# Fold stage of a transformer layer: earlier load issue, seven result buffers, quarter sums on GpSimd

## The edit

Loads of step n + 2 are issued in step n, and the first ones ahead of the constants. The result buffers `fob` go from four to seven. Stores of the operands of step n are issued in step n + 1. The 84 operands are given to the steps at 7/8 and then 5/2 a step, where it was 3/4 and then 2, so that they end in step 55 and not in step 62. The sums of quarters move from VectorE to GpSimd, each made one operand before it is used. The work on the gate and the memory moves from ahead of the fold into steps 3 to 11. The first normalisation, two columns' worth in a step, is done one in a step in steps 55 to 62.

```diff
 def norms(s):
     for gi in range(12):
-        if gi % 6 in (2, 3):
+        if gi % 6 in (2, 3) or gi == 0:
             continue
...
-    fob = [at(f"fob{i}", O_RG + 16384 + 2048 * i, 1024, BF16) for i in range(4)]
+    fob = [at(f"fob{i}", O_RG + 10240 + 2048 * i, 1024, BF16) for i in range(7)]
...
-            return min(84, (m - 2) * 3 // 4 if m < 32 else 22 + 2 * (m - 31))
+            return min(84, (m - 2) * 7 // 8 if m < 32 else 25 + 5 * (m - 31) // 2)
...
     def sync_prog(e):
+        sync_fold_load(e, 0)
+        e.dma_start(out=b1s[:], in_=b1_in[:]).then_inc(ld_b1, 16)
+        sync_fold_load(e, 1)
         e.dma_start(out=idn[:], in_=idn_in[:]).then_inc(ld_const, 16)
...
-    def sync_fold(e, n):
+    def sync_fold_load(e, n):
         if n < NI:
             if n >= 3:
                 e.wait_ge(p_w1, n - 2)
...
+    def sync_fold(e, n):
+        if n < 62:
+            sync_fold_load(e, n + 2)
...
-        for i in fold_time(n + 3 if n > 0 else 3):
+        for i in fold_time(n + 2):
             if i % 7 == 0:
...
-        for i in fold_time(n - 2):
+        if n == 34:
+            for idx in range(8):
+                sync_wm(e, idx)
+        for i in fold_time(n - 1):
             sync_fo(e, i)
-        if n == 63:
-            for i in list(fold_time(62)) + list(fold_time(63)):
-                sync_fo(e, i)
...
     def scalar_prog(e):
-        e.wait_ge(ld_const, 16 * 7)
-        e.activation(gt[:], gt[:], AF.Sigmoid).then_inc(a_gate, 1)
...
+        if n == 3:
+            e.wait_ge(ld_const, 16 * 6)
+            e.activation(gt[:], gt[:], AF.Sigmoid).then_inc(a_gate, 1)
...
             if j >= 3:
-                e.wait_ge(d_fsum, 4 * it + j - 2)
-            if i >= 4:
-                e.wait_ge(st_fo[i % 4], 16 * (i // 4))
+                e.wait_ge(p_fsum, 4 * it + j - 2)
+            if i >= 7:
+                e.wait_ge(st_fo[i % 7], 16 * (i // 7))
...
     def vector_fold(e, n):
...
-            if j == 3:
-                e.tensor_tensor(a22, a21, a22, op=OP.add).then_inc(d_fsum, 1)
-            elif j == 4:
-                e.tensor_tensor(a21, a11, a21, op=OP.subtract).then_inc(d_fsum, 1)
-            elif j == 5:
-                e.tensor_tensor(a11, a22, a11, op=OP.subtract).then_inc(d_fsum, 1)
-            elif j == 6:
-                e.wait_ge(d_fsum, 4 * it + 3)
-                e.tensor_tensor(a12, a12, a11, op=OP.subtract).then_inc(d_fsum, 1)
             if i >= 1:
                 vector_flo(e, i - 1)
...
+        if n == 3:
+            e.wait_ge(ld_const, 16 * 6)
+            e.tensor_copy(idb[:], idn[:]).then_inc(d_const, 1)
...
+        if 4 <= n < 12:
+            vector_mz(e, n - 4)
+        if 55 <= n < 63:
+            vector_norm(e, 0, n - 55)
...
+        for i in fold_time(n):
+            if i % 7 in (2, 3, 4, 5):
+                gpsimd_fsum(e, i // 7, i % 7 + 1)
...
+    def gpsimd_fsum(e, it, j):
+        f = fsb[it % 2]
+        a11, a21 = f[:, 0:512], f[:, 512:1024]
+        a12, a22 = f[:, 1024:1536], f[:, 1536:2048]
+        e.wait_ge(d_fl, 7 * it + (1, 1, 2, 3)[j - 3])
+        if j > 3:
+            e.wait_ge(p_fsum, 4 * it + j - 3)
+        if j == 3:
+            e.tensor_tensor(a22, a21, a22, op=OP.add).then_inc(p_fsum, 1)
...
```

More of the change, by code:

```diff
@@ L322, in _build_nc @@
     ld_const = sem("ld_const")
+    ld_b1 = sem("ld_b1")
     d_const = sem("d_const")
@@ L340, in _build_nc @@
     d_vs = sem("d_vs")
-    d_fsum = sem("d_fsum")
+    p_fsum = sem("p_fsum")
     a_fh = sem("a_fh")
     d_fl = sem("d_fl")
-    st_fo = [sem(f"st_fo{i}") for i in range(4)]
+    st_fo = [sem(f"st_fo{i}") for i in range(7)]
     ld_ps = sem("ld_ps")
@@ L462, in sync_prog @@
         e.dma_start(out=boT[:], in_=bo_in[:]).then_inc(ld_const, 16)
-        e.dma_start(out=b1s[:], in_=b1_in[:]).then_inc(ld_const, 16)
         e.dma_start(out=b2T[:], in_=b2_in[:]).then_inc(ld_const, 16)
@@ L523, in sync_fold @@
             sync_bn(e, 0, j)
-        if n == 34:
-            for idx in range(8):
-                sync_wm(e, idx)
         if n == 46:
@@ L543, in sync_fo @@
         w, c = i // 28, i // 7 % 4
-        e.dma_start(out=ws[w][EMIT[i % 7][0], :, c, :], in_=fob[i % 4][:]
-                    ).then_inc(st_fo[i % 4], 16)
+        e.dma_start(out=ws[w][EMIT[i % 7][0], :, c, :], in_=fob[i % 7][:]
+                    ).then_inc(st_fo[i % 7], 16)
     def sync_bn(e, blk, j):
@@ L574, in sync_weights @@
         if k == 0 and u in (0, 1, 2):
[L575 to L579, removed]
+            for j in range(7):
+                e.wait_ge(st_fo[j], 16 * uses(28 * (w + 1), 7, j))
+        if q == 1:
+            for j in range(7):
+                e.wait_ge(st_fo[j], 16 * uses(84, 7, j))
         if k == 0 and u in (6, 8):
@@ L851, in scalar_fold @@
             if j >= 3:
-                e.wait_ge(d_fsum, 4 * it + j - 2)
-            if i >= 4:
-                e.wait_ge(st_fo[i % 4], 16 * (i // 4))
-            e.copy(fob[i % 4][:, 0:512],
+                e.wait_ge(p_fsum, 4 * it + j - 2)
+            if i >= 7:
+                e.wait_ge(st_fo[i % 7], 16 * (i // 7))
+            e.copy(fob[i % 7][:, 0:512],
                    fsb[it % 2][:, qt * 512:qt * 512 + 512]).then_inc(a_fh, 1)
@@ L1095, in vector_prog @@
         e.memset(ones[:], 1.0).then_inc(d_const, 1)
[L1096 to L1116, removed]
         for n in range(64):
             vector_fold(e, n)
-        vector_flo(e, 83)
         for idx in range(9, 16, 2):
@@ L1137, in vector_flo @@
         e.wait_ge(a_fh, i + 1)
-        e.tensor_tensor(fob[i % 4][:, 512:1024],
+        e.tensor_tensor(fob[i % 7][:, 512:1024],
                         fsb[it % 2][:, qt * 512:qt * 512 + 512],
-                        fob[i % 4][:, 0:512], op=OP.subtract).then_inc(d_fl, 1)
+                        fob[i % 7][:, 0:512], op=OP.subtract).then_inc(d_fl, 1)
     def vector_fold(e, n):
@@ L1148, in vector_fold @@
         e.wait_ge(ld_w2[n % 3], 16 * (n // 3 + 1))
+        if n == 0:
+            e.wait_ge(ld_b1, 16)
         if c == 0:
@@ L1158, in vector_fold @@
             f = fsb[it % 2]
-            a11, a21 = f[:, 0:512], f[:, 512:1024]
-            a12, a22 = f[:, 1024:1536], f[:, 1536:2048]
             if j == 0 and it >= 8:
@@ L1167, in vector_fold @@
                                     ).then_inc(d_vs, 1)
-            if j == 3:
-                e.tensor_tensor(a22, a21, a22, op=OP.add).then_inc(d_fsum, 1)
-            elif j == 4:
-                e.tensor_tensor(a21, a11, a21, op=OP.subtract).then_inc(d_fsum, 1)
-            elif j == 5:
-                e.tensor_tensor(a11, a22, a11, op=OP.subtract).then_inc(d_fsum, 1)
-            elif j == 6:
-                e.wait_ge(d_fsum, 4 * it + 3)
-                e.tensor_tensor(a12, a12, a11, op=OP.subtract).then_inc(d_fsum, 1)
             if i >= 1:
                 vector_flo(e, i - 1)
+            if i == 83:
+                vector_flo(e, 83)
         if 5 <= n < 37 and n % 4 == 1:
             vector_bn(e, 0, n // 4 - 1)
+        if n == 3:
+            e.wait_ge(ld_const, 16 * 6)
+            e.tensor_copy(idb[:], idn[:]).then_inc(d_const, 1)
+            e.tensor_copy(nmb[:], nmf[:]).then_inc(d_const, 1)
+            e.wait_ge(a_gate, 1)
+            e.tensor_scalar(gm[:], gt[:], -1.0, 1.0, op0=OP.mult, op1=OP.add
+                            ).then_inc(d_const, 1)
+        if 4 <= n < 12:
+            vector_mz(e, n - 4)
+        if 55 <= n < 63:
+            vector_norm(e, 0, n - 55)
         if n == 40:
@@ L1187, in vector_fold, with vector_mz @@
                 vector_slot(e, s, 0, 168)
+    def vector_mz(e, j):
+        t = mzt[:, 257 * j:257 * j + 257]
+        e.tensor_scalar(mzt[:, 257 * j:257 * j + 256],
+                        mzt[:, 257 * j:257 * j + 256],
+                        gt[:, j // 2:j // 2 + 1], None, op0=OP.mult
+                        ).then_inc(d_mz, 1)
+        e.wait_ge(d_mz, 3 * j + 1)
+        e.tensor_copy(mzh[:, 258 * j:258 * j + 257], t).then_inc(d_mz, 1)
+        e.wait_ge(d_mz, 3 * j + 2)
+        e.tensor_tensor(mzl[:, 258 * j:258 * j + 257], t,
+                        mzh[:, 258 * j:258 * j + 257], op=OP.subtract
+                        ).then_inc(d_mz, 1)
     def vector_bn(e, blk, j):
@@ L1785, in gpsimd_fold @@
                 gpsimd_slot(e, s, 0, 168)
+    def gpsimd_fsum(e, it, j):
[7 more added lines that the diff above has]
+            e.tensor_tensor(a22, a21, a22, op=OP.add).then_inc(p_fsum, 1)
+        elif j == 4:
+            e.tensor_tensor(a21, a11, a21, op=OP.subtract).then_inc(p_fsum, 1)
+        elif j == 5:
+            e.tensor_tensor(a11, a22, a11, op=OP.subtract).then_inc(p_fsum, 1)
+        else:
+            e.tensor_tensor(a12, a12, a11, op=OP.subtract).then_inc(p_fsum, 1)
     def gpsimd_conv(e, gi, k, c):
```

## What the kernel has to compute

```python
# x: 16 sequences of 2048 tokens, 1024 features, float32
x = x + attn(layernorm(x), Wq, Wk, Wv, Wo, bo, betas, mem, z)   # 4 heads of 256, causal,
                                                              # gated with a memory term
xn = layernorm(x).reshape(8, 4096, 1024)                       # a group is one core's tokens
h1 = einsum('gmh,goh->gmo', xn, W1) + b1[:, None, :]            # 4096 inner features
h2 = einsum('gmo,gho->gmh', h1, W2) + b2[:, None, :]            # nothing nonlinear in between
x = x + h2.reshape(x.shape)
```

## Where the time went without the edit

| | before |
|---|---|
| time, median of 3 runs | 3076.17 us |
| lowest and highest run | 3071.42, 3246.23 us |
| time of the profiled execution | 3071.02 us |
| span of the slowest core, profiled | 3069.5 us |
| spans of the cores | 3047.5 to 3069.5 us |
| TensorE busy | 2750.8 us (90%) |
| VectorE busy | 1786.1 us (58%) |
| ScalarE busy | 1280.1 us (42%) |
| GpSimd busy | 1689.8 us (55%) |
| DMA | 519.50 MB, mean 169 GB/s |

### Profiler output for the unedited kernel

One profiled execution on the slowest core, in us unless ns is written; L12 is line 12 of the kernel. 1 busy time (PEld: TensorE's weight loads), 2 busy tenths in 40 slices (PEclk: granted clock), 3 DMA queues, 4 the chain that ended last, 5 costly groups with the idle time before them and its releaser, 6 DMA issues.

```text
span 3069.5 us, 49971 instructions; the slowest of 8 cores (3047.5 to 3069.5 us)
## 1 busy us (share of the span) xinstructions
PE 2750.8 (90%) x14805; PEld 1487.4 (48%) x15056; DVE 1786.1 (58%) x2389; ACT 1280.1 (42%) x2417; POOL 1689.8 (55%) x1268
## 2 busy tenths in 40 slices
PE   6778778999996889998897999999989999988899
PEld 2333333444443666666344444444446777644344
DVE  4445475545514788787476775454136665655863
ACT  2223224425323555556333325244246666643332
POOL 4552125528523577676787767265223434477985
PEclk9898889999998999999998999999999999999999
DMA  5656856765875434333745779747752131265546
GB/s 148 181 169 189 206 158 204 224 204 178 248 212 180 136 114 152 108 118 118 236 145 164 224 221 250 229 146 225 206 172 97 63 118 43 90 198 166 170 143 216
DMA packets 184313, 519.50 MB, mean 169 GB/s; under 512 B 20336, under 2 KB 36976, under 8 KB 160368
## 3 DMA queue, kind: packets, MB, share of 16 engines
q1 hardware_dynamic: 184048, 516.30, 55.4%
HBM read 357.79 MB, written 158.43 MB: 168 GB/s over the span
## 4 chain that ended last, share of the span: by engine, by line
PE 61%; DVE 13%; issue 10%; DMA 10%; POOL 2%; ACT 2%; SPq 2%; DVEq 1%; ACTq 0%; POOLq 0%
PE pb L1609 13%; PE pb L1611 13%; PE pb L1607 13%; PE pb L1669 8%; DMA w2f<-w2t 6%; PE pb L1720 3%; PE pb L1723 3%; PE pb L1726 3%; DVE g L1410 2%; DVE mx L1450 2%; DVE fob L1138 1%; DVE s L1300 1%; DMA psb<-wot 1%; DVE s L1430 1%; PE pb L1622 1%
## 5 line engine op out<-in xcount | busy, mean ns | idle before, releaser
L1607 PE MATMUL pb<-op,wrg 128*128 128x512 bf16 x1690 | 648.7, 384 | 35.2 <-POOL op L1790 20.3
L1611 PE MATMUL pb<-op,wrg 128*128 128x512 bf16 x1695 | 650.2, 384 | 2.2 <-issue 0.4
L1609 PE MATMUL pb<-op,wrg 128*128 128x512 bf16 x1693 | 649.9, 384 | 2.4 <-issue 0.5
L1877 POOL TENSOR_TENSOR pt<-s,pt 128x512 bf16<-128x512 f32 (+1 forms) x320 | 370.6, 1163 | 427.8 <-ACT s L1078 424.5
L1790 POOL TENSOR_TENSOR op<-g,op 128x512 bf16<-128x512 f32 x272 | 392.2, 1454 | 189.3 <-ACT op L1026 189.2
L1524 PE MATMUL pb<-w2b,w1r 128*128 128x512 bf16 x1506 | 366.4, 404 | 118.7 <-POOL w2b L1781 104.7
L1669 PE MATMUL pb<-hbq,hbk 128*128 128x512 bf16 (+3 forms) x1838 | 392.4, 350 | 5.3 <-issue 0.8
L1720 PE MATMUL pb<-hbv,pt 128*128 128x257 bf16 x1088 | 296.8, 273 | 41.3 <-DVE mix L1471 23.7
L1524 PEld LDWEIGHTS pb<-w2b,w1r 128*128 128x128 bf16 x1536 | 156.1, 103 | 328.5 <-issue 171.1
L1723 PE MATMUL pb<-hbv,pt 128*128 128x256 bf16 x1088 | 297.9, 274 | 0.0
L1726 PE MATMUL pb<-hbv,pt 128*128 128x257 bf16 x1088 | 295.9, 272 | 0.0
(11 more groups left out here) (142 smaller groups left out, 4536.3 us busy)
## 6 DMA issues: line engine op xcount, KB each, us to landing
wrg<-ws SPq DMA_DIRECT2D x140, 1024.0 KB, 6.5
ws<-fob SPq DMA_DIRECT2D x84, 256.0 KB, 5.1
v_s<-vo SPq DMA_DIRECT2D x64, 257.0 KB, 4.4
hbv<-v_s SPq DMA_DIRECT2D x8, 2056.0 KB, 10.1
w1f<-w SPq DMA_DIRECT2D x32, 512.0 KB, 6.1
w2f<-w2t SPq DMA_DIRECT2D x64, 256.0 KB, 6.5
bnt<-x SPq DMA_DIRECT2D x32, 512.0 KB, 6.6
g<-xt SPq DMA_DIRECT2D x32, 512.0 KB, 9.9
```

The costliest lines, as they stand in the source:

```text
L1607: e.matmul(acc[:], lh, rh, start=(fresh and c == 0), stop=False, skip_group_check=True)
L1609: e.matmul(acc[:], lh, rl, start=False, stop=False, skip_group_check=True)
L1611: inst = e.matmul(acc[:], ll, rh, start=False, stop=(c == 3), skip_group_check=True)
L1877: e.tensor_tensor(pt[X % 4][:, 512 + q0:1024], sb[x % NS][:, q0:512], pt[X % 4][:, q0:512], op=OP.subtract).then_inc(p_lo, 1)
```

## Expected

Late weight loads, queued behind SyncE's wait for VectorE, were taken to bound the fold; start, steps and evictions summed to its end near 413 instead of 485 us, so 3076 - 72 = 3004, rounded to 3000 us, range 2975 to 3035.

## Measured

New time over old: 0.9597, so faster.

| | before | after |
|---|---|---|
| time, median | 3076.17 us | 2962.27 us |
| lowest and highest run of after | | 2960.53, 2963.97 us |
| ratio to before, 95% interval | | 0.9597 [0.9511, 0.9683] |
| span of the slowest core, profiled | 3069.5 us | 2960.3 us |
| VectorE busy | 1786.1 us | 1789.6 us |

The kernel became some 4% faster (3.7% by the two medians of the table). The fold ends 114 us earlier on the slowest core, 110 us by the median of the cores, and that is the whole gain; nothing behind it moved by more than a few microseconds.

What follows compares the result with a forecast made beforehand.

Steps and rivals of the forecast that it cites:

- main mechanism: Fold: weights arrive late behind SyncE's wait for VectorE's low halves; loads two steps ahead and seven buffers remove it from their front.
- one that was too short: The evictions in the fold: 10 us in the sum of the stage.
- What bounds the fold: Fold: late weights, not matmuls, set the pace; SyncE stood 268 us before result stores, waiting for VectorE's low halves.
- The start: Start of the fold: constants' chain leaves VectorE's head, TensorE starts at about 14 us, 11 sooner.
- The first 32 steps: First half of the fold: 32 steps of 6.0 us each.
- The floor from the transfers: Whole fold: 78 MB at some 250 GB/s when full, so 310 us at the least.
- The eviction and steps 32 to 54: Middle of the fold: 10 us for the evictions, 23 steps of 6.3 us with two and a half operands each.
- The last nine steps: End of the fold: 9 steps of 5.8 us, shortened by spreading the first normalisation.
- The sums on GpSimd: Fold: VectorE loses sums of 2.29 us; GpSimd gains them on top of 2.23 and 1.49 us a step, under 5.3.
- strongest counter-case: Fold: GpSimd and VectorE slow each other, transfers fill, steps stay 7 us, only the start won: about 3060; within 2%: 0.28.

## Review

### Why the forecast was right, and where it was too small

The forecast was 3000 us, range 2975 to 3035, faster by over 2% with 0.70. It was faster by some 4%, at 2962 us, below the range: 114 us gained against some 75. Direction and main mechanism were right; most terms of the sum were too long, and one that was too short hid a part of that.

**The main cause** of the gain is the order in which SyncE issues the transfers of the fold. With this order alone, and everything else of the kernel before kept, the time fell from 3072 to between 2993 and 3001 us, some 79 of the 110 us. About half of it is the distance: loads of weights issued two steps ahead, not one, are worth 41 us there, and 36 us in the changed kernel when undone alone (2998 against 2962 us). They are won mostly in steps 0 to 31, which took TensorE 214 us before and 168 with this order, 6.9 and 5.4 us a step; with the new order but loads one step ahead they took 203 us. The rest, 35 us, comes from loading the operand pieces a step later and storing results a step earlier. It is won mostly in steps 34 to 54, 132 us before and 106 with it. In the kernel before SyncE stood there up to 8.9 us ahead of a piece with finished stores behind it; that this wait was the reason is argued from the trace, and which of the two moves did it was not tried. The other 30 us or so of the gain are some 13 at the start and 21 in the last ten steps, less 6 that steps 34 to 54 gave back.

**What bounds the fold.** The forecast said that late weights set the pace, behind SyncE's wait for VectorE's low halves. Right: SyncE's wait ahead of the result stores fell from 268 to 150 us, and it was 217 us again with the loads one step ahead. The matmuls came to run nearly without a gap, at a granted clock of 0.97 over the fold.

**The start.** Said: TensorE starts 11 us sooner, at 14. It started at 11.4 us instead of 26.4 on the slowest cores, 13.5 us sooner by the median. The kernels with the old order of the constants all began the first low half at 23 us, those with the new one at 10 us.

**The first 32 steps.** Said: 6.0 us a step, on the ground that the transfers would be near full. This is the term that was mis-sized most: on the slowest core they took 169 us, 5.3 us each, which accounts for 23 of the 42 us by which the stage's end was missed (413 forecast, 371 measured). The floor from the transfers was computed rightly, 310 us for 78 MB at 250 GB/s, and it lies below the 340 us that the matmuls need. But the forecast then set the step above both floors, 4.9 us from the transfers and 5.3 from the matmuls, as if the two got in each other's way. They hardly did: from 50 to 100 us a step took 5.2 us with the transfers at a share of 0.87, and from 200 to 300 us, at a share of 0.99 and 239 GB/s, it still took 5.3 us.

**The eviction and steps 32 to 54.** Said: 10 us for the eviction and 6.3 us a step with two and a half operands. On the slowest core the two steps with the eviction took 25 us, some 15 more than two others, so this term was too short by 5; the steps themselves came to 5.6 us. Together 144 us where 155 were forecast. The forecast's direction, that more operands a step take some back, was right, with a size of 6 us: at two a step TensorE took 103.6 us for steps 34 to 54, the matmuls' own time, against 109.3. With two and a half operands and the sums back on VectorE it was 103.6 us as well, so the loss takes both the pacing and the sums on GpSimd. Seven buffers pay only together with two and a half operands: with four and that pacing it was 134 us and a kernel some 25 us slower, but the kernel before with SyncE's order alone, four buffers and two operands a step, also took 103.6 us there.

**The last nine steps.** Said: 5.8 us each, and that the spread normalisation shortens them. TensorE took 5.2 us each, from 8.0 before. The forecast's reason fits the runs: all kernels with the spread normalisation took 52 to 53 us from step 54 to the end, with the pacing, the buffers, the sums or the distance undone one at a time, and the two with SyncE's new order and the old normalisation took 73. That the operands now end in step 55 is not needed: at two a step, ending in step 61, the last steps were as short (52.6 against 52.0 us) and the whole kernel no slower (2954 to 2957 us). What the spreading alone gives was not run.

**The sums on GpSimd.** Said: VectorE is relieved of sums of 2.29 us each, and GpSimd has room. GpSimd has room, but VectorE is not relieved. With the sums put back on VectorE the kernel took 2954 us, up to 8 less than with them on GpSimd. From 50 to 250 us VectorE was busy 127.3 us with low halves, bias products and sums together, and 133.0 us with the first two alone when GpSimd made the sums: its low halves then took 1532 in place of 1097 ns, its bias products 1510 in place of 965 ns. The price of 2.29 us was read from a stretch in which most sums stood behind GpSimd. Over the whole fold of the kernel before a sum took 1.08 us in the mean, 0.68 us when GpSimd wasn't in its way. The forecast named this as its strongest counter-case, at 3060 us; the mechanism was there, its size was 4 to 8 us.

The Trainium skill, "SBUF — State Buffer", section "Who interferes with whom", says that a VectorE instruction with two inputs in SBUF contends with a GpSimd instruction that reads SBUF, over ports that one of them holds as an exclusive lock. The traces agree: all three kinds of VectorE instruction here have two such inputs, and of the 48 sums in the kernel before 34 took 0.68 us, while the 14 that began during a low half on GpSimd took 1.64 or 2.61 us and ended 0.55 us behind it.

**Clock.** The granted clock over the fold rose from 0.89 to 0.97. It followed the gaps: windows in which the matmuls ran without a gap stand at 1.00, that is 2.4 GHz, in both kernels. On the slowest cores it stood at half for some 102 us of the fold before, in 14 stretches, and for 20.5 us after, 17 of them in the eviction, where TensorE waited up to 8.6 us for a bank. With the loads one step ahead it was 0.94. TensorE's busy time for the fold's matmuls fell by 26 us (366 to 340 us), though the trace of before has 30 of 1536 matmuls missing: when the gaps close, the matmuls themselves get shorter too.

### What to carry to other kernels

When one engine issues all transfers in order, look at what its queue waits for and what stands ready behind that wait; a load wants to be issued when its buffer comes free, ahead of stores that wait for work of the same step. Where two resources are near full at once, a time near the larger of their floors is possible if loads run far enough ahead. Time a stage on the engine that it ends with: an engine that feeds it can gain or lose a lead without the stage changing. Before moving elementwise work from VectorE to GpSimd, price what GpSimd's new work does to VectorE's remaining instructions.

### What the runs showed of the hardware

- Taking 31 sums off VectorE's 200 us window made it busier there (133.0 against 127.3 us), because its other instructions got 40% and 56% longer while GpSimd worked more.
- A VectorE sum of 128x512 f32 took 0.68 us by itself; of 15 that began during a GpSimd instruction in the kernel before, 14 ended 0.55 us behind that instruction, at 1.64 or 2.61 us in all.
- Transfers at a share of 0.97 to 0.99 land late and still cost little: from 200 to 320 us a result store of 256 KB took a median of 12.5 us to land, against 3.6 us in the first 250 us of the kernel before, and with loads two steps ahead the matmuls kept 5.3 us a step.
- The mean rate of the fold rose from 171 to 226 GB/s on the slowest core, and to 225 to 229 GB/s on all eight at once, with nearly the same bytes (79 and 81 MB).
